# Attention with relative positions: maxima ahead of a second, turned product of the scores

## The edit

- The window in DRAM has rows of 384, not 256. ScalarE writes 256 elements a row of each head: the products, and ahead of them the constant (the first product, spread over 128 columns by a second pass). GpSimd's two operations on them go. Both tiles under the relative term thereby have one base, the keys with the end of the table below them, and the order of the key columns is changed to that.
- VectorE adds scores and window in place in the window (the outer half goes to a scratch buffer that is never read) and finds the maximum of each row.
- For every 8 heads TensorE turns the maxima (128x8) in the bank of the relative products, ScalarE and VectorE split them in three bf16 parts, and they go by DMA to DRAM and back as rows 96 to 98 of the query stack; the key stack has -1 there.
- 16 slots after the scores TensorE writes the turned tiles of a head: the two outer ones by a second bf16 product of 99 rows (keys by queries), the two under the relative term by turning the window, and the shift by the maximum added to these by a product of 256 columns.
- ScalarE's exponential reads that bank and writes the probabilities; its exponential in SBUF and its copy go. The values' product follows 22 slots after the scores instead of 10, and what comes behind it moves by as much.
- Rings: 6 windows instead of 4, 3 skew buffers instead of 2, 3 query stacks instead of 2.

```diff
-LAG_EXP, LAG_T, LAG_EV, LAG_PV = 2, 4, 5, 10
+LAG_ST, LAG_EXP, LAG_PV = 16, 17, 22
-RELV_SLOTS = (22,) * 6 + (26,) * 6 + (30,) * 4
+RELV_SLOTS = (34,) * 6 + (38,) * 6 + (42,) * 4
-TAIL = 52
+TAIL = 60
...
+        def key_columns(qt):
+
+            first = S + 2 * P if qt == 0 else (qt - 1) * P
+            return [first] + [t * P + (S if t < qt else 0) for t in TILE_AT[qt][1:]]
...
             def write_d(g):
-                sp.wait_ge(g_d, 2 * (g + 1))
+                sp.wait_ge(a_r, g + 1)
...
-                              [[WIN + 1, P], [P * WIN, GRP], [1, P]])
+                              [[SKEW + 1, P], [P * SKEW, GRP], [1, WIN]])
...
+            def write_maxima(m):
+                sp.wait_ge(a_max, 2 * (m + 1))
+                sp.wait_ge(v_max, 2 * (m + 1))
+                if m >= 2:
+                    sp.wait_ge(s_ml, 16 * (m - 1))
+                sp.dma_start(d_max[m % 2], maxT[:, :, :]).then_inc(s_mw, 16)
+
+            def load_maxima(m):
+                u, half = divmod(m, NH // HB)
+                sp.wait_ge(s_mw, 16 * (m + 1))
+                if u >= 2 * QRING:
+                    sp.wait_ge(t_st, NH * (u - 2 * QRING + 1))
+                dst = q_st[SHIFT:SHIFT + 3, u // 2 % QRING, half * HB:(half + 1) * HB, u % 2 * P:(u % 2 + 1) * P]
+                sp.dma_start(dst, d_max[m % 2].rearrange("h a q -> a h q")).then_inc(s_ml, 16)
...
+                m, at = divmod(n, HB)
+                if at == 3 and 1 <= m <= HEADS // HB:
+                    write_maxima(m - 1)
+                if at == 5 and 1 <= m <= HEADS // HB:
+                    load_maxima(m - 1)
...
-            def d_rows_of(g):
-
-                pool.wait_ge(a_r, g + 1)
-                if g:
-                    pool.wait_ge(g_d, 2 * g)
-                rows = d_rows[:, g % DRING, :, :]
-                pool.tensor_tensor(steps[:, :, :], band[:, :].unsqueeze(1).to_broadcast([P, GRP, P]),
-                                   rows[:, :, 0:1].to_broadcast([P, GRP, P]), ALU.mult).then_inc(g_d, 1)
-                pool.wait_ge(g_d, 2 * g + 1)
-                pool.tensor_tensor(rows, rows, steps[:, :, :], ALU.add).then_inc(g_d, 1)
...
             def probs(n):
-                act.wait_ge(v_l, n + 1)
-                act.activation(lrow[:, n % LRING, :], lrow[:, n % LRING, :], ACT.Exp, bias=mins[:, n % 8:n % 8 + 1],
-                               scale=-1.0).then_inc(a_p, 1)
-
-            def copy_probs(n):
-                act.wait_ge(t_t, n + 1)
+                act.wait_ge(t_st, n + 1)
...
-                act.activation(pT[:, n % PRING, :, :].rearrange("p a b -> p (a b)"), p_t[n % 2][:, :], ACT.Copy)\
-                   .then_inc(a_t, 1)
+                act.activation(pT[:, n % PRING, :, :].rearrange("p a b -> p (a b)"), p_t[n % 2][:, :], ACT.Exp)\
+                   .then_inc(a_p, 1)
...
-                act.activation(d_rows[:, g % DRING, :, :].rearrange("p a b -> p (a b)"), p_r[:, :], ACT.Copy)\
+                products = p_r[:, :].rearrange("p (a b) -> p a b", b=P)
+                act.activation(d_rows[:, g % DRING, :, P:WIN], products, ACT.Copy)
+                act.activation(d_rows[:, g % DRING, :, 0:P], products[:, :, 0:1].to_broadcast([P, GRP, P]), ACT.Copy)\
                    .then_inc(a_r, 1)
...
-                dve.tensor_tensor_reduce(halves[0], halves[1], rel, -1.0, BIG, ALU.add, ALU.min,
-                                         mins[:, n % 8:n % 8 + 1]).then_inc(v_l, 1)
+                dve.tensor_tensor_reduce(two_blocks(JUNK_AT + n % 2 * WIN),
+                                         p_s[n % 2][:, :].rearrange("p (a c) -> p a c", c=WIN), two_blocks(ZERO_AT),
+                                         1.0, -BIG, ALU.add, ALU.max,
+                                         maxima[:, n // HB % 4, n % HB:n % HB + 1]).then_inc(v_l, 1)
...
-            def turn_probs(n):
-                pe.wait_ge(a_p, n + 1)
+            def turn_maxima(m):
+
+                pe.wait_ge(v_l, HB * (m + 1))
+                pe.wait_ge(a_r, min(AHEAD + 2 * m + 3, GROUPS))
+                turn(p_r[0:HB, 0:P], maxima[:, m % 4, :]).then_inc(t_max, 1)
+
+            def shifted_scores(n):
+
+                u, h = divmod(n, NH)
+                b, qt = divmod(u, QT)
+                g, j = divmod(n, GRP)
...
+                if n % HB == 0:
+                    pe.wait_ge(s_ml, 16 * (n // HB + 1))
                 if n >= 2:
-                    pe.wait_ge(a_t, n - 1)
-                for t in range(QT):
-                    i = TILE_AT[n // NH % QT].index(t)
-                    last = turn(p_t[n % 2][:, t * P:(t + 1) * P], lrow[:, n % LRING, i * P:(i + 1) * P])
-                last.then_inc(t_t, 1)
+                    pe.wait_ge(a_p, n - 1)
+                source = key_columns(qt)
+                for i in (2, 3):
+                    pe.matmul(p_t[n % 2][:, i * P:(i + 1) * P], k_st[:, b % 2, h // 2, source[i]:source[i] + P],
+                              query_stack(n), start=True, stop=True)
+                for i in (0, 1):
+                    pe.matmul(p_t[n % 2][:, i * P:(i + 1) * P], win[:, g % BRING, j, i * P:(i + 1) * P], ident[:, :],
+                              start=(i == 0), stop=False, is_transpose=True)
+                pe.matmul(p_t[n % 2][:, 0:WIN], shift16[:, :], query_stack(n).unsqueeze(1).to_broadcast([SHIFT + 3, 2, P]),
+                          start=False, stop=True).then_inc(t_st, 1)
```

More of the change, by code:

```diff
@@ L57 @@
 WIN = 2 * P
+SKEW = 3 * P
+HB = 8
+SHIFT = 2 * ROWS
 AHEAD = 3
-LRING = 6
+QRING = 3
 PRING = 2 * NH
-BRING = 4
-SRING = 2
+BRING = 6
+SRING = 3
 DRING = 2
@@ L85 @@
 W_SLOT = 0
-TAIL = 52
+TAIL = 60
 SLOTS = HEADS - NH + TAIL
+REL_AT = {g: g - 2 if g < AHEAD + 1 else GRP * (g - AHEAD) for g in range(2, GROUPS)}
+WINDOW_AT = {g: 5 if g == 2 else GRP * (g - 1) for g in range(2, GROUPS)}
+REL_IN = {n: g for g, n in REL_AT.items()}
+WINDOW_IN = {n: g for g, n in WINDOW_AT.items()}
 def due(n, offset):
@@ L109, in plan_jobs @@
         jobs += [(name, due_batch(n, at)) for name, at in BATCH_JOBS.items() if due_batch(n, at) is not None]
+        jobs += [(name, due(n, at)) for name, at in LATE_JOBS.items() if due(n, at) is not None]
     return {job: i for i, job in enumerate(jobs)}
@@ L154, in build @@
         xnT = sb("xnT", [P, S + MRP])
-        qk32 = sb("qk32", [P, QKCOLS])
+        qk32 = sb("qk32", [P, KCOLS])
         qk_parts = sb("qk_parts", [P, 3, QKCOLS], BF16)
-        q_st = sb("q_st", [2 * ROWS, 2, NH, HALF], BF16)
-        k_st = sb("k_st", [2 * ROWS, 2, NH // 2, KCOLS], BF16)
+        q_st = sb("q_st", [SHIFT + 3, QRING, NH, HALF], BF16)
+        k_st = sb("k_st", [SHIFT + 3, 2, NH // 2, KCOLS], BF16)
         vv = sb("vv", [P, 2, 7, NH, DK + 1])
[L160 to L165, removed]
+        d_rows = sb("d_rows", [P, DRING, GRP, WIN])
+        rel_space = sb("rel_space", [P, BRING * GRP * WIN + 3 * WIN])
+        ZERO_AT, JUNK_AT = BRING * GRP * WIN, (BRING * GRP + 1) * WIN
+        win = rel_space[:, 0:ZERO_AT].rearrange("p (b g c) -> p b g c", b=BRING, g=GRP)
+        zeros = rel_space[:, ZERO_AT:ZERO_AT + WIN]
+        maxima = sb("maxima", [P, 4, HB])
+        maxT = sb("maxT", [HB, 3, P], BF16)
         pT = sb("pT", [P, PRING, QT, P])
@@ L241, in build @@
         s_pk = [sem(f"k_parts_written{i}") for i in range(2)]
-        s_ql = [sem(f"q_stack_loaded{i}") for i in range(2)]
+        s_ql = [sem(f"q_stack_loaded{i}") for i in range(QRING)]
         s_kl = [sem(f"k_stack_loaded{i}") for i in range(2)]
@@ L245, in build @@
         s_br = [sem(f"window_loaded{i}") for i in range(BRING)]
+        s_one = sem("key_ones_loaded")
+        s_mw = sem("maxima_written")
+        s_ml = sem("maxima_loaded")
         s_xe = sem("x_end_loaded")
@@ L318, in window_edge, with window_loads, staged, query_stack @@
             return {0: (0, 64), QT - 1: (192, WIN)}.get(qt)
-        def edges_before(g):
-            return sum(window_edge(i) is not None for i in range(g))
+        def window_loads(g):
+            return 16 * sum(1 if window_edge(i) is None else 2 for i in range(g % BRING, g + 1, BRING))
+        def staged(name, b):
+            if name == "q":
+                return qk32[:, 0:S]
+            return k32_first if b == 0 else qk32[:, :]
         def rel_needs(eng, n_group):
             hb = n_group * GRP // (2 * NH)
-            eng.wait_ge(s_ql[hb % 2], 16 * 6 * (hb // 2 + 1))
+            eng.wait_ge(s_ql[hb % QRING], 16 * 6 * (hb // QRING + 1))
+        def query_stack(n):
+            u, h = divmod(n, NH)
+            return q_st[:, u // 2 % QRING, h, u % 2 * P:(u % 2 + 1) * P]
+        def key_columns(qt):
+            first = S + 2 * P if qt == 0 else (qt - 1) * P
+            return [first] + [t * P + (S if t < qt else 0) for t in TILE_AT[qt][1:]]
         block = ctx.enter_context(nc.Block())
@@ L359, in write_q_parts @@
                 if b >= 2:
-                    sp.wait_ge(s_ql[0], 16 * 6 * (b - 1))
-                    sp.wait_ge(s_ql[1], 16 * 6 * (b - 1))
```

(119 more changed lines are left out.)

178 lines of the change are left out of this document (98 added, 80 removed).

## What the kernel has to compute

```python
B, S, H, NH, MRP = 4, 512, 128, 16, 64          # DK = 8, 256 heads of one 128-query tile in all
xn = layernorm(x)
idx = clip(r[None, :] - r[:, None], -MRP, MRP) + MRP
rk, rv = embK[idx], embV[idx]
q, k, v = (proj(W, b) for (W, b) in ...)         # xn @ W.T + b, split in 16 heads of 8
logits = einsum('bhqd,bhkd->bhqk', q, k) + einsum('bhqd,qkd->bhqk', q, rk)
w = softmax(logits, axis=-1)
out = einsum('bhqk,bhkd->bhqd', w, v) + einsum('bhqk,qkd->bhqd', w, rv)
s = out.transpose(0, 2, 1, 3).reshape(B, S, H) @ Wo.T + bo
g = silu(ffn(xn))                                # an FFN with blockwise FP4 rounding
return x + s * g
```

## The kernel as it stood

| | us |
|---|---|
| median of 3 runs | 496.19 (495.33 to 497.55) |
| the profiled execution | 499.59 |
| its span | 496.7 |
| TensorE (PE) busy | 401.9 (81%) |
| VectorE (DVE) busy | 379.9 (76%) |
| ScalarE (ACT) busy | 377.8 (76%) |
| GpSimd (POOL) busy | 339.3 (68%) |
| DMA queue of SyncE, packets' share of 16 engines | 49.9% |

### Its profile

One profiled execution on the slowest core, in us unless ns is written; L12 is line 12 of the kernel. 1 busy time (PEld: TensorE's weight loads), 2 busy tenths in 40 slices (PEclk: granted clock), 3 DMA queues, 4 the chain that ended last, 5 costly groups with the idle time before them and its releaser, 6 DMA issues.

```text
span 496.7 us, 16840 instructions
## 1 busy us (share of the span) xinstructions
PE 401.9 (81%) x6431; PEld 316.4 (64%) x6431; DVE 379.9 (76%) x999; ACT 377.8 (76%) x765; POOL 339.3 (68%) x432
## 2 busy tenths in 40 slices
PE   3413777998898996989799987988899999998884
PEld 1102555777677684777567775867767676777663
DVE  6798488797679697887679697976688787979742
ACT  2203897989789996889588987887698989888850
POOL 5464547568495968786766958786587868686454
PEclk9999999999899999999899999999799999999995
DMA  6586654367744453467743453668535353535200
GB/s 174 141 157 143 164 155 130 107 199 168 165 113 129 114 177 113 147 178 164 164 122 95 111 167 107 176 164 180 120 110 144 93 168 104 163 97 143 63 13 16
DMA packets 93197, 66.53 MB, mean 134 GB/s; under 512 B 4988, under 2 KB 92862, under 8 KB 93118
## 3 DMA queue, kind: packets, MB, share of 16 engines
q1 hardware_dynamic: 93118, 65.47, 49.9%
HBM read 42.25 MB, written 23.21 MB: 132 GB/s over the span
## 4 chain that ended last, share of the span: by engine, by line
PE 36%; ACT 21%; DMA 13%; issue 13%; POOL 8%; DVE 6%; SPq 3%; DVEq 0%; POOLq 0%; ACTq 0%
PE p_t L1111 10%; ACT pT L717 8%; PE p_pv L1213 8%; DMA d_skew<-d_rows 7%; ACT lrow L709 7%; PE p_rv L1236 4%; DMA win<-d_skew 4%; PE p_s L1185 4%; PE p_m L1275 2%; PE p_m L1288 2%; PE p_m L1111 2%; POOL d_rows L565 2%; DVE lrow L936 1%; ACT pv_sb L791 1%; PE p_m L1149 1%
## 5 line engine op out<-in xcount | busy, mean ns | idle before, releaser
L936 DVE CUSTOM_DVE_ANT_1 lrow<-p_s,win 128x512 f32<-128x512 f32 x240 | 161.2, 672 | 79.6 <-PE p_s L1185 72.3
L709 ACT ACTIVATE lrow<-lrow,mins 128x512 f32<-128x512 f32 x256 | 188.8, 738 | 2.2 <-DVE mins L936 2.2
L1111 PE MATMUL p_t<-ident,lrow 128*128 128x128 f32 x1024 | 159.5, 278 | 29.7 <-ACT pT L717 26.0
L717 ACT ACTIVATE pT<-p_t 128x512 f32<-128x512 f32 x256 | 156.0, 610 | 1.4 <-PE p_t L1111 1.4
L1111 PEld LDWEIGHTS p_t<-ident,lrow 128*128 128x128 f32 x1024 | 117.8, 142 | 57.8 <-issue 32.1
L1185 PE MATMUL p_s<-k_st,q_st 96*128 96x128 bf16 (+1 forms) x640 | 100.7, 256 | 9.2 <-DMA k_st<-d_parts 4.9
L565 POOL TENSOR_TENSOR d_rows<-d_rows,steps 128x512 f32<-128x512 f32 x64 | 82.1, 1283 | 5.0
L562 POOL TENSOR_TENSOR steps<-band,d_rows 128x512 f32<-128x512 f32 x64 | 69.2, 1081 | 11.5 <-ACT d_rows L725 11.4
L1213 PE MATMUL p_pv<-pT,vv 128*9 128x128 f32 x2048 | 69.8, 278 | 0.7 <-ACT pT L717 0.7
L1185 PEld LDWEIGHTS p_s<-k_st,q_st 96*128 96x128 bf16 x640 | 48.3, 98 | 25.3 <-issue 8.3
L1213 PEld LDWEIGHTS p_pv<-pT,vv 128*9 128x9 f32 x2048 | 50.3, 92 | 12.5 <-issue 10.9
(11 more groups left out here) (150 smaller groups left out, 664.9 us busy)
## 6 DMA issues: line engine op xcount, KB each, us to landing
d_skew<-d_rows SPq DMA_DIRECT2D x64, 256.0 KB, 3.3
win<-d_skew SPq DMA_DIRECT2D x32, 512.0 KB, 4.0
win<-d_skew SPq DMA_DIRECT2D x32, 384.0 KB, 3.5
d_parts<-qk_parts SPq DMA_DIRECT2D x12, 224.0 KB, 3.1
k_st<-d_parts SPq DMA_DIRECT2D x8, 336.0 KB
k_st<-d_parts SPq DMA_DIRECT2D x8, 224.0 KB
d_parts<-qk_parts SPq DMA_DIRECT2D x12, 128.0 KB, 3.9
q_st<-d_parts SPq DMA_DIRECT2D x16, 96.0 KB
```

The lines of the kernel that those rows point to most:

```text
L709: act.activation(lrow[:, n % LRING, :], lrow[:, n % LRING, :], ACT.Exp, bias=mins[:, n % 8:n % 8 + 1], scale=-1.0).then_inc(a_p, 1)
L717: act.activation(pT[:, n % PRING, :, :].rearrange("p a b -> p (a b)"), p_t[n % 2][:, :], ACT.Copy)\
L936: dve.tensor_tensor_reduce(halves[0], halves[1], rel, -1.0, BIG, ALU.add, ALU.min, mins[:, n % 8:n % 8 + 1]).then_inc(v_l, 1)
L1111: return pe.transpose(dst, src, ident[0:rows, 0:rows])
```

## Measured

The edit cost 21.6% of the run time.

The changed kernel takes 604.65 us (median of 4 runs, 601.26 to 606.19) against 495.86 us for the kernel before in the same comparison: 1.216 times as long, 95% interval 1.2111 to 1.2208. Forecast were 468 us, 8 times in 10 between 444 and 497. Times are medians of all runs of a kernel; each ratio compares only its fast runs, since a few executions lie over 1.5% above the fastest of the same kernel.

The account below looks back on a forecast made before the run. The prediction took TensorE, freed from waiting for ScalarE, to become the limit at about 1.58 us a head instead of 1.69; 256 heads save about 28 us, start and tail cancelling, giving 468 us, 8 times in 10 between 444 and 497.

Parts of the forecast that it names:

- GpSimd loses its largest work, but it was not in the way.: GpSimd in a steady stage: the change takes away its largest work, but no gain was counted from that.
- The maxima come too late: Two DMAs on one queue behind doubled skew writes delay TensorE's slot: about 515 us; any slower outcome had chance 0.18.
- a loss of 64 us: TensorE waiting for late maxima: 2 us lost every 8 heads, more than is won.
- the forecast gain of 28 us: All 256 heads: about 28 us saved as TensorE goes from 1.69 to about 1.58 us a head.
- TensorE is held by ScalarE, and 30 to 48 us can be won: Before a head's turning, TensorE waits 26.0 us for the copy and 21.8 us for the exponential, partly overlapping.
- TensorE needs 1.49 to 1.65 us a head and becomes the limit: TensorE's work per head after the change, against 1.69 us a head before; it limits at about 1.58 us.
- The 0.06 us: TensorE's estimated extra work per head, with three bf16 products replacing two of four turns in one burst; up to 0.2.
- The 0.04 us that fewer pieces of the scores should give back: TensorE's scores: 7 pieces instead of 10 in four heads, giving back some 0.04 us a head.
- The lag of 12 more heads costs the tail about what the start gains.: Start and tail of the kernel: the longer lag about cancels out, as those slots lack half of the work.

## Afterwards

### Why the prediction was wrong

The kernel became slower by 109 us, and some 90 of these are due to one line of the change that the prediction did not look at. The 64 blank columns of the edge windows (those of the first and last query tile of each batch), which GpSimd had zeroed, are loaded by a DMA whose source has a step of 0, so that 512 packets read the same 256 bytes of DRAM. Such a load took 10.6 us to land, and the engines behind it waited in the eight of sixteen units that have an edge: VectorE alone sat idle for 90.1 us in 23 waits that end just after such a load has landed. Three runs show it. With GpSimd's memset put back and all else as changed, the kernel took 514.68 us instead of 604.65, or 1.032 times the kernel before instead of 1.216. With the same load from 512 different rows, it landed in 4.3 us and the kernel took 521.82 us. With that line alone put into the kernel before, it took 630.41 us instead of 499.35.

Point by point:

- "GpSimd loses its largest work, but it was not in the way." For its time this stands: in the 14 units between the first and the last, with the blanks back on GpSimd, it did 128 us less than before and nothing was won. But the prediction stopped there and put what became of GpSimd's smaller work at nothing. It never asked where each piece went; the small memsets went to the one queue that the windows depend on. This missing term is the step that failed, and with about 90 us it is larger than all the others.
- The maxima come too late: this was the way in which the prediction saw it end slower, at 515 us. That it could end slower was said, but by another mechanism than the one that did it. TensorE did wait 49.1 us for maxima in the changed kernel, but only behind the blank loads: with the blanks given to GpSimd, the kernel took 514.68 us with the trip of the maxima and 515.93 us without it (1.0323 and 1.032 times the kernel before). That the first of these is so near to the 515 of the prediction is chance. The 515 does not follow from the forecast either: a loss of 64 us against the forecast gain of 28 us gives 532.
- TensorE is held by ScalarE, and 30 to 48 us can be won. This step fell too, apart from the blanks. In the kernel before, with ScalarE's exponential cut from 512 to 64 columns a head, ScalarE did 84 us less and the time fell by 9 us, from 500.86 to 491.89. A wait that is put down to ScalarE tells who came last, not what is won when it comes sooner: the chain of work followed back from the last instruction then went through DMA (36%) and GpSimd (29%), where it had been 13% and 8%. The change relieves GpSimd as well, and that did not help either. With GpSimd's blanks, the 14 units between the first and the last took 376.85 us after the change and 376.78 before it, with 87 us less work of ScalarE.
- TensorE needs 1.49 to 1.65 us a head and becomes the limit. The upper end is summed wrongly: two turns (0.31 us), two products of 0.15 and one of up to 0.33 are 0.94 us against the 0.62 of four turns, up to 0.32 us more and not 0.2, and by that bound nothing need be won. The 0.06 us that the forecast used was an estimate, and nearly right: with the blanks given to GpSimd, in the last three units ahead of the last one (48 heads), TensorE was busy with the turned tiles for 29.42 us, against 29.56 before, where the forecast had added 2.9 us. The 0.04 us that fewer pieces of the scores should give back did not come: 18.41 us against 18.47 for these heads. But TensorE was not the limit: without the product that adds the shift, its busy time fell from 400.4 to 384.1 us and the kernel took 513.65 us instead of 514.68. The Trainium skill, Perfetto Trace Analysis, section Identifying the Most-Contended Engine, says that the share of time in which matmuls are busy is not a good measure of how close TensorE's work is to the roofline. No run here measures that distance; what this case shows is that at 87% busy in the steady units (326.70 of 376.85 us) 16 us less work gave 1 us, which is within the noise.
- "The lag of 12 more heads costs the tail about what the start gains." It does not. With GpSimd's blanks, the last unit and the tail took 53.46 us against 44.34, the first unit 35.20 against 29.08. These 15 us, with 1.2 us ahead of the first head, are what remains of the loss (513.2 against 496.7 us of span). In the first unit one wait of VectorE, 11.0 us, ends 0.11 us after a window load has landed, so late windows are a part of it. That the rest comes from the lag is argued; no run isolates it.

The packets' size does not explain the slow load of the 64 columns. The Trainium skill, DMA: Bandwidth & Descriptors, section Why small descriptors are slow (HBM only), gives packets of 256 bytes an overhead of 27%. No run here measures that overhead. Transfers of 512 such packets landed in 4.3 us from many rows and in 10.6 us from one row, so with the size alike it is the one address that counts. Writes to the buffers around that row are not the cause: the last of these loads was issued after the last such write had landed, and took 10.6 us.

What sets the pace of the steady units stays open. It is neither the length of ScalarE's exponential (shortened in the kernel before alone), nor the trip of the maxima, nor the shift product. The chain that ended last, with GpSimd's blanks, goes to and fro between TensorE (35%), VectorE (19%), ScalarE (13%) and DMA (13%), with 14% in which nothing that the profile shows was waited for. That may point to the hand-over between engines that work in a fixed order with two banks each; it was not tried.

### What to carry to other kernels

A DMA source with a step of 0 looks free, and can be the slowest transfer of the kernel: have a compute engine with time to spare write constants, or read them from as many rows as there are packets. When an engine is relieved, list every instruction that it loses and ask of each where it has gone, the small ones too. Before a gain is counted from a wait, shorten the thing waited for in the kernel before and see what comes next: here 84 us less of ScalarE's work was worth 9 us.

### What the runs showed of the hardware that was not expected

- 512 reads of one 256-byte DRAM row took 10.6 us from issue to landing (8.5 us in the kernel before with this line alone), 512 reads of different rows 4.3 us. The kernel before already has such a load, the value bias spread over all partitions in 384 reads of one 512-byte row. It took more than twice as long as a larger load of the input. That is a hint and no more, as other transfers are in the queue beside both, and two loads of 64 KB took 5.3 us in the median:

```profile
pT<-in_L_attn_x SPq DMA_DIRECT2D x1, 256.0 KB, 2.8
v_bias<-in_L_attn_bv SPq DMA_DIRECT2D x1, 192.0 KB, 6.4
```

- The busy share of the DMA queue does not show it. The packets' time was 52.7% of 599.5 us with the slow loads and 59.5% of 513.2 us without them. On 16 engines that is 5055 against 4886 us, 169 us for 16,896 more packets, or about 10 ns a packet, less than the mean of all (45 ns). Only the time to landing and the chain that ended last show it. Which part of the memory serves one address so slowly, no run here tells. The queue's packets, MB and share, with the slow loads and with GpSimd's blanks:

```profile
q1 hardware_dynamic: 111233, 86.66, 52.7%
```

```profile
q1 hardware_dynamic: 94337, 82.46, 59.5%
```
